# A gated attention block: the stacked query and key features kept in memory in the stacks' row order

## The chip, the cores and the metric

The kernel runs on one core of a Trainium2 chip. The time is the device time of one execution in microseconds (us), lower is better. A core has TensorE (PE, matrix products; PEld is its loading of weights), VectorE (DVE), ScalarE (ACT), GpSimd (POOL) and SyncE (SP). SP computes nothing here: it issues most of the transfers between the chip's DRAM and the on-chip memory of 128 partitions, which 16 DMA engines then carry out.

## What is computed

The reference is a gated block of two layers over x, 4 batches of 512 tokens of 256 features. The part that matters here is the attention of the second layer, 16 heads of 16 features each:

```python
q = (src @ Wq + bq).reshape(B, T, N_HEAD, HEAD_DIM)
k = (src @ Wk + bk).reshape(B, T, N_HEAD, HEAD_DIM)
v = (src @ Wv + bv).reshape(B, T, N_HEAD, HEAD_DIM)
scores = jnp.einsum('bqhd,bkhd->bhqk', q, k) * scale
probs = jax.nn.softmax(scores, axis=-1)
attn = jnp.einsum('bhqk,bkhd->bqhd', probs, v).reshape(B, T, D_MODEL)
```

Ahead of it stands a first layer without a softmax, behind it a mixture of four experts with a router, which picks one expert for each token. Inputs and outputs are float32.

## The kernel before

The attention is computed batch by batch. Its queries and keys come as features x tokens: four chunks j of 128 features (q in j = 0 and 1, k in j = 2 and 3), each 128 x 512. To reach float32 precision with a faster matmul form, each chunk is split in two parts: the high part is rounded (ACT, L585, counted by `hi_done`), the low part is the rest (DVE, L687, `lo_done`). Both lie in the tile `HL` (128 partitions x 4 chunks x 2 parts x 512).

A score needs high x high + low x high + high x low. Instead of three matmuls of 16 rows, the kernel stacks them in the rows of one: for a head, `QS` holds 48 rows (q high, q low, q high) and `KS` 48 rows (k high, k high, k low). Two heads of a pair stand at partitions 0 and 64 (c = 0 and 1, from the two chunks of a side). The rows have to move across partitions for this, so SP stores `HL` to `qk_dram` (`store_qk`, one transfer per chunk, L307) and loads it back in pieces of 16 rows (`load_stack`, L329 and L332): 12 loads for each group g of four heads, 6 to QS and 6 to KS. Group 0 of batch 0 comes from HL directly (`load_parts`).

The scores are computed twice. A first matmul (L888, `amax<-KS,QS`, 16 per group) only serves DVE's row maxima (L741). These are negated, split, transposed (`mT`, L750), moved through `m_dram` into rows 48 and 49 of QS (`move_maxima`, L338 and L341), and the second matmul (L900) over 50 rows yields the scores less their maximum, which ACT exponentiates (L593).

The order of work is written out by hand against a step counter u: 64 steps per batch, 16 per group, one score each. Maxima run 24 steps ahead of the scores, so that L888 for group g of a batch begins at step 16g - 24. The tables `BLOCKS`, `EVICT`, `VECTOR`, `QUEUE` and `GPSIMD` say at which step, relative to a batch, an engine takes on each other piece of work: the next batch's first layer and projections run beside the scores of the present one. SP has no clock: it walks its table in order and issues as soon as the waits of the entry permit. For SP an entry waits for: the part in HL (a store), all stores of the side's chunks (group 0's loads) and the scores that last used the rows (each group's loads), the transposed maxima and then their own store's landing (a move). SP also issues the tail's weight loads (FIRST_LAYERS and SECOND_LAYERS).

Semaphores rise by 16 per transfer: `stack_loaded[g]` counts a group's loads, `qk_stored[j]` a chunk's stores. PE waits for `stack_loaded` before the first L888 of each group (L882).

Of the kernel before, what the change touches and what calls it, by code (L numbers as in the profile page):

```python
# [14 lines left out]
def gated_block_kernel(nc, x, ctx, g_xattn, g_ffn, wq, bq, wk, bk, wv, bv, gqw, gkw, wo, bo,  # L15
# [23 lines left out]
    qk_dram = nc.dram_tensor("qk_dram", (4, 2, P, S), fp32, kind="Internal").ap()  # L39
# [6 lines left out]
    with es:  # L46
# [160 lines left out]

        def score_bank(u):

            return (sc + side)[u % 4] if u >= WIDE else sc[u % 2]  # L210
# [5 lines left out]
        def rows_of(c, n):  # L216
# [26 lines left out]
        QUEUE = {-117: ("load", 0), -42: ("store", 0), -39: ("store", 1), -37: ("store", 2), -36: ("stack", (0, "q")), -34: ("store", 3),  # L243
                 -31: ("stack", (0, "k")), -22: ("stack", (1,)), -6: ("stack", (2,)), 2: ("stack", (3,))}
# [40 lines left out]
        def sp_program(sp):  # L285
# [14 lines left out]
            def store_qk(b, j):  # L300

                if j == 0:

                    for g in range(G):
                        wait(sp, stack_loaded[g], b * 192)
                sp.wait_ge(lo_done, b * 4 + j + 1)
                sp.dma_start(qk_dram[j, :, :, :].rearrange("h p n -> p h n"), HL[:, j, :, :].bitcast(fp32)).then_inc(qk_stored[j], 16)  # L307
# [8 lines left out]
            def load_stack(b, g, sides="qk"):  # L316

                if g == 0:
                    for j in range(4)[2 * (sides == "k"):4 - 2 * (sides == "q")]:
                        sp.wait_ge(qk_stored[j], b * 16 + 16)  # L320
                elif b == 0:
                    for j in range(4):
                        sp.wait_ge(qk_stored[j], 16)
                wait(sp, sc_full, (b - 1) * UNITS + 16 * (g + 1))
                for c in range(2):
                    for i, (qpart, kpart) in enumerate(((0, 0), (1, 0), (0, 1))):
                        at = 64 * c + 16 * i
                        if "q" in sides:
                            sp.dma_start(QS[at:at + DH, 2 * g:2 * g + 2, :].bitcast(fp32), qk_dram[c, qpart, 32 * g:32 * g + 32, :].rearrange("(r d) n -> d r n", d=DH))\  # L329
                                .then_inc(stack_loaded[g], 16)  # L330
                        if "k" in sides:
                            sp.dma_start(KS[at:at + DH, 2 * g:2 * g + 2, :].bitcast(fp32), qk_dram[2 + c, kpart, 32 * g:32 * g + 32, :].rearrange("(r d) n -> d r n", d=DH))\  # L332
                                .then_inc(stack_loaded[g], 16)
# [44 lines left out]
            for j in range(4):  # L378
                store_qk(0, j)
# [16 lines left out]
            for u in range(BEGIN, END):  # L396
                for b, (what, i) in at(QUEUE, u):
                    if what == "load" and b > 1:
                        load_tokens(b)
                        load_context(b)  # L400
                    elif what == "store":
                        store_qk(b, i)
                    elif what == "stack":
                        if b > 0:
                            load_stack(b, *i)
                    elif what == "maxima":
                        move_maxima(b, i)
# [8 lines left out]
        def pool_program(pool):  # L416
# [85 lines left out]
            def split_early(w, part):  # L502
                n = (KD, NF)[w % 2] // 2
                whole, high, low = [t[:, part * n:(part + 1) * n, :] for t in expert_weights(w)]
                if (w, part) == EARLY[0][:2]:
                    pool.wait_ge(w_early, EARLY_LOADS * 16)
                    pool.wait_ge(pv_done, (B - 1) * 16)
                    for j in range(4):
                        pool.wait_ge(qk_stored[j], B * 16)
# [47 lines left out]
        def act_program(act):  # L557
# [7 lines left out]
            def side_work(task, i, b):  # L565
# [10 lines left out]
                elif task in "qk":  # L576
# [3 lines left out]
                    wait(act, qk_stored[j], b * 16)  # L580
# [233 lines left out]
        def pe_program(pe):  # L814
# [63 lines left out]
            def score_for_maxima(m):  # L878

                g, u, chunk, c = maximum_of(m)  # L880
                if m % 16 == 0:
                    pe.wait_ge(stack_loaded[g % G], g // G * 192 + 192)  # L882
# [442 lines left out]
```

## Time and profile before

| what | value |
|---|---|
| median of 3 runs | 566.42 us (565.59 to 569.97) |
| the profiled execution | 567.17 us, span 565.2 us |
| mean granted TensorE clock | 0.898 |
| PE, PEld busy | 84%, 49% of the span |
| DVE, ACT, POOL busy | 69%, 43%, 37% |
| stores of HL to qk_dram | 16 of 512 KB, 3.8 us from issue to landing |
| loads from qk_dram | 180 of 64 KB (90 to QS, 90 to KS), 3.2 us |
| DMA moved | 54.99 MB, mean 97 GB/s |

The profiled execution took 0.75 us more than the median. The attention's batches fill the span from about 56 to 374 us; routing and experts follow. [...]

### The profile page before, as it was taken

The numbers are of one execution on the slowest core, as the hardware profiler recorded it, in microseconds if no ns is written. First come the engines' busy times: TensorE is split into PE (matmuls) and PEld (weight loads), VectorE is DVE, ScalarE is ACT, GpSimd is POOL, SyncE is SP. The second block draws the span as 40 slices with busy tenths as digits, with TensorE's granted clock in tenths as the row PEclk, the third lists the DMA queues.
The fourth block names the chain that finished last, engine by engine and source line by source line (L and its number), as shares of the span: only waits on it lengthen the run. The fifth ranks groups of instructions, "written<-read, shape, count | busy, mean of one in ns | idle before, by whom it ended". The sixth has DMA issues, their size and how long they took to land. (4 is left out here: it accounts for less than half of the span.)

```text
span 565.2 us, 8313 instructions
## 1 busy us (share of the span) xinstructions
PE 473.2 (84%) x2535; PEld 275.1 (49%) x2535; DVE 390.6 (69%) x871; ACT 243.5 (43%) x483; POOL 207.4 (37%) x273
## 2 busy tenths in 40 slices
PE   3986999998999999999998689872399998988960
PEld 2634534343334344334343243231299888988960
DVE  4544579787678997678989869739955555554651
ACT  1111005655353654353656635583055554543630
POOL 4162102311004413404404429541545555555551
PEclk9979589997898997898999988797579999998995
DMA  7517550653184552362674770020101111111120
GB/s 228 144 54 221 166 83 3 225 179 87 38 131 98 189 205 56 100 116 54 152 225 115 180 161 2 2 77 1 65 29 56 58 63 44 59 41 54 59 54 18
DMA packets 40126, 54.99 MB, mean 97 GB/s; under 512 B 12685, under 2 KB 24475, under 8 KB 40092
## 3 DMA queue, kind: packets, MB, share of 16 engines
q1 hardware_dynamic: 34272, 38.37, 26.9%
q0 software_dynamic: 5328, 15.74, 8.6%
q10 hardware_dynamic: 492, 0.47, 0.3%
q8 instruction: 16, 0.26, 0.2%
q14 instruction: 18, 0.15, 0.1%
HBM read 36.73 MB, written 17.83 MB: 97 GB/s over the span
## 5 line engine op out<-in xcount | busy, mean ns | idle before, releaser
L741 DVE TENSOR_REDUCE mx<-amax 128x1 f32<-128x512 f32 x256 | 166.3, 677 | 47.3 <-PE amax L888 47.1
L593 ACT ACTIVATE probs<-sc 128x512 f32<-128x512 f32 x232 | 128.2, 596 | 160.0 <-PE sc L900 157.2
L888 PE MATMUL amax<-KS,QS 48*128 48x512 f32 x256 | 106.5, 497 | 12.4 <-DVE mx L741 6.1
L900 PE MATMUL sc<-QS,KS 50*128 50x512 f32 x232 | 93.0, 473 | 9.9 <-ACT probs L593 7.6
L900 PEld LDWEIGHTS sc<-QS,KS 50*128 50x128 f32 x232 | 37.4, 193 | 100.8 <-ACT probs L593 49.3
L888 PEld LDWEIGHTS amax<-KS,QS 48*128 48x128 f32 x256 | 42.1, 197 | 33.1 <-DVE mx L741 19.4
L1256 PE MATMUL amax<-W_hi,hid_hi 128*128 128x256 f32 x160 | 47.4, 296 | 4.6 <-DVE hid_lo L1156 4.3
L1256 PE MATMUL amax<-W_hi,hid_lo 128*128 128x256 f32 x160 | 46.0, 287 | 0.0
L1256 PE MATMUL amax<-W_lo,hid_hi 128*128 128x256 f32 x160 | 46.0, 287 | 0.0
L531 POOL TENSOR_TENSOR an<-av,rec 128x256 f32<-128x256 f32 x16 | 10.2, 637 | 91.1 <-DVE rec L730 91.0
L429 POOL TENSOR_SCALAR var_eps<-mv 128x4 f32<-128x4 f32 x12 | 2.8, 235 | 104.9 <-DVE mv L624 104.9
L912 PE MATMUL pv<-probs,V1b 128*32 128x512 f32 x256 | 39.6, 696 | 0.5 <-ACT probs L593 0.5
L1073 ACT ACTIVATE t_a<-sc,b_col 128x256 f32<-128x256 f32 x40 | 19.3, 484 | 44.4 <-PE sc L1246 44.4
L1012 POOL DMA_INDIRECT out_dram<-slot_z,ids_now x22 | 24.2, 1100 | 35.4 <-DVE slot_z L1196 32.0
L912 PE MATMUL pv<-probs,V1a 128*32 128x512 f32 x256 | 37.0, 651 | 0.2 <-DVE av L727 0.2
L1256 PEld LDWEIGHTS amax<-W_hi,hid_hi 128*128 128x128 f32 x160 | 31.3, 196 | 6.9 <-DVE hid_lo L1156 6.4
L826 PE MATMUL side<-xcT,w_first 128*128 128x512 f32 x52 | 33.6, 756 | 0.0
L1246 PE MATMUL sc<-slot_xT,W_hi 128*128 128x256 f32 x160 | 31.4, 292 | 1.5 <-DVE slot_xT L1150 1.5
L1256 PEld LDWEIGHTS amax<-W_lo,hid_hi 128*128 128x128 f32 x160 | 31.4, 196 | 0.0
L1256 PEld LDWEIGHTS amax<-W_hi,hid_lo 128*128 128x128 f32 x160 | 31.3, 196 | 0.0
L1156 DVE TENSOR_TENSOR hid_lo<-t_a,hid_hi 128x512 fp32r<-128x512 f32 x40 | 27.0, 689 | 6.0 <-ACT hid_hi L1074 5.4
L1246 PEld LDWEIGHTS sc<-slot_xT,W_hi 128*128 128x128 f32 x160 | 26.1, 200 | 1.9 <-issue 1.9
(223 smaller groups left out, 907.9 us busy)
## 6 DMA issues: line engine op xcount, KB each, us to landing
qk_dram<-HL SPq DMA_DIRECT2D x16, 512.0 KB, 3.8
QS<-qk_dram SPq DMA_DIRECT2D x90, 64.0 KB, 3.2
KS<-qk_dram SPq DMA_DIRECT2D x90, 64.0 KB, 3.2
W_sb<-in_L_ffn_W SPq DMA_DIRECT2D x8, 512.0 KB, 4.6
xc<-in_x SPq DMA_DIRECT2D x4, 512.0 KB, 3.4
xc<-in_ctx SPq DMA_DIRECT2D x4, 512.0 KB, 4.5
x_dram<-xc POOLq DMA_DIRECT2D x4, 512.0 KB, 3.5
res_dram<-t_a POOLq DMA_DIRECT2D x4, 512.0 KB, 3.9
```

The source lines that it names most:

```text
L531: nc.gpsimd.tensor_tensor(an[:, :, g % 2, :], av_v[:, :, 0:DH], rec[:, :].unsqueeze(2).broadcast_to([P, S // 32, DH]), ALU.mult).then_inc( ...
L593: nc.scalar.activation(probs[:, n % 8, c * 512:(c + 1) * 512], score_bank(u)[:, :], ACT.Exp, scale=SCALE).then_inc(exp_done, 1)
L741: nc.vector.reduce_max(mx[:, to:to + 1], amax[m % 3][:, :], AX.X).then_inc(max_done, 1)
L826: last = nc.tensor.matmul(bank[:, :], w[:, k, c * P:(c + 1) * P], src[:, k, :], start=(k == 0), stop=(k == KD - 1))
L888: nc.tensor.matmul(amax[m % 3][:, :], QS[rows, pair, chunk * P:(chunk + 1) * P], KS[rows, pair, :], start=True, stop=True).then_inc(A_full, 1)
L900: nc.tensor.matmul(score_bank(u)[:, :], KS[rows, pair, kc * P:(kc + 1) * P], QS[rows, pair, :], start=True, stop=True).then_inc(sc_full, 1)
L912: last = nc.tensor.matmul(pv[32 * hh:32 * hh + 32, :], V1[b % 2][:, kc, 8 * c + pair, :], probs[:, (2 * r + hh // 2) % 8, c * 512:(c + 1) ...
L1012: nc.gpsimd.indirect_dma_start(out_rows, bass.IndirectOffsetOnAxis(ap=ids_now[:, a:a + 1], axis=0), slot_z[:, a, :], None, bounds_check=NT ...
L1073: nc.scalar.activation(hid[:, q % 2, f % 2, :], hid_bank[f % 4], ACT.Relu, bias=bias)
L1156: nc.vector.tensor_tensor(low, hid[:, q % 2, :, :], high.bitcast(fp32), ALU.subtract).then_inc(hid_split, 1)
L1246: last = nc.tensor.matmul(hid_bank[f % 4], w, slot_xT[:, xp, k, :], start=((k, (xp, wp)) == steps[0]), stop=((k, (xp, wp)) == steps[-1]))
L1256: last = nc.tensor.matmul(amax[a][:, 0:D], (hid_hi, hid_lo)[xp][:, f, a * P:(a + 1) * P], w, start=(f == 0 and (xp, wp) == PARTS[0]), stop ...
```

## The change

`qk_dram` gets the row order of the stacks: for each chunk and each pair of heads, three slots of 16 rows, as they stand in QS or KS. A chunk is stored in three transfers instead of one, each of one part (the high part goes to two slots, the low part to one), and each waits only for its own part. In return a group's two sides are loaded with 48 rows per transfer, 4 loads per group instead of 12. In SP's table the stores stand at steps -43 to -34 instead of -42 to -34, group 1's loads at -23 instead of -22, and group 2's at -13 instead of -6. The counts of the waits follow.

```diff
-    qk_dram = nc.dram_tensor("qk_dram", (4, 2, P, S), fp32, kind="Internal").ap()
+    qk_dram = nc.dram_tensor("qk_dram", (4, H // 2, 3, DH, S), fp32, kind="Internal").ap()
...
+        def stacks_filled(g, b):
+
+            return (b * 4 + (0 if g else 8)) * 16 if b else 0
+
...
-        QUEUE = {-117: ("load", 0), -42: ("store", 0), -39: ("store", 1), -37: ("store", 2), -36: ("stack", (0, "q")), -34: ("store", 3),
-                 -31: ("stack", (0, "k")), -22: ("stack", (1,)), -6: ("stack", (2,)), 2: ("stack", (3,))}
+        QUEUE = {-117: ("load", 0), -43: ("store", (0, 0)), -42: ("store", (0, 1)), -40: ("store", (1, 0)), -39: ("store", (1, 1)), -38: ("store", (2, 0)),
+                 -37: ("store", (2, 1)), -36: ("stack", (0, "q")), -35: ("store", (3, 0)), -34: ("store", (3, 1)),
+                 -31: ("stack", (0, "k")), -23: ("stack", (1,)), -13: ("stack", (2,)), 2: ("stack", (3,))}
...
-                sp.wait_ge(lo_done, b * 4 + j + 1)
-                sp.dma_start(qk_dram[j, :, :, :].rearrange("h p n -> p h n"), HL[:, j, :, :].bitcast(fp32)).then_inc(qk_stored[j], 16)
+                sp.wait_ge((hi_done, lo_done)[part], b * 4 + j + 1)
+                for slot in (((0, 2), (1,)), ((0, 1), (2,)))[j // 2][part]:
+                    sp.dma_start(qk_dram[j, :, slot, :, :], HL[:, j, part, :].bitcast(fp32)).then_inc(qk_stored[j], 16)
...
-                for c in range(2):
-                    for i, (qpart, kpart) in enumerate(((0, 0), (1, 0), (0, 1))):
-                        at = 64 * c + 16 * i
-                        if "q" in sides:
-                            sp.dma_start(QS[at:at + DH, 2 * g:2 * g + 2, :].bitcast(fp32), qk_dram[c, qpart, 32 * g:32 * g + 32, :].rearrange("(r d) n -> d r n", d=DH))\
-                                .then_inc(stack_loaded[g], 16)
-                        if "k" in sides:
-                            sp.dma_start(KS[at:at + DH, 2 * g:2 * g + 2, :].bitcast(fp32), qk_dram[2 + c, kpart, 32 * g:32 * g + 32, :].rearrange("(r d) n -> d r n", d=DH))\
-                                .then_inc(stack_loaded[g], 16)
+                for side_of, to, first in (("q", QS, 0), ("k", KS, 2)):
+                    for c in range(2):
+                        if side_of in sides:
+                            sp.dma_start(to[64 * c:64 * c + 3 * DH, 2 * g:2 * g + 2, :].bitcast(fp32),
+                                         qk_dram[first + c, 2 * g:2 * g + 2, :, :, :].rearrange("r i d n -> (i d) r n")).then_inc(stack_loaded[g], 16)
```

The instructions of PE, DVE, ACT and POOL stay in their order. SP's queue changes; the first place is group 0 of batch 1, from the first store of the batch's chunks to the loads of KS. A row names the transfer's destination and source and the destination's shape. Before:

```order
L307 DMA qk_dram<-HL 128x2x512
L338 DMA m_dram<-mT 4x32x32
L341 DMA QS<-m_dram 2x2x512 x2
L307 DMA qk_dram<-HL 128x2x512 x2
L329 DMA QS<-qk_dram 16x2x512 x6
L384 DMA W_sb<-in_L_ffn_W 128x1024
L307 DMA qk_dram<-HL 128x2x512
L332 DMA KS<-qk_dram 16x2x512 x6
```

With the change:

```order
L313 DMA qk_dram<-HL 8x16x512 x3
L340 DMA m_dram<-mT 4x32x32
L343 DMA QS<-m_dram 2x2x512 x2
L313 DMA qk_dram<-HL 8x16x512 x6
L334 DMA QS<-qk_dram 48x2x512 x2
L387 DMA W_sb<-in_L_ffn_W 128x1024
L313 DMA qk_dram<-HL 8x16x512 x3
L334 DMA KS<-qk_dram 48x2x512 x2
```

The sequence is the same; each store became three, with a destination of 8x16x512, and six loads became two. The second place is SP's queue in batch 3, from the move of the old batch's last maxima (L338) to the load after group 3's. With the change:

```order
L340 DMA m_dram<-mT 4x32x32
L343 DMA QS<-m_dram 2x2x512 x2
L334 DMA QS<-qk_dram 48x2x512 x2
L334 DMA KS<-qk_dram 48x2x512 x2
L397 DMA xcT<-in_L_ffn_W 128x4x256
L334 DMA QS<-qk_dram 48x2x512 x2
L334 DMA KS<-qk_dram 48x2x512 x2
L340 DMA m_dram<-mT 4x32x32
L343 DMA QS<-m_dram 2x2x512 x2
L397 DMA oC<-in_L_ffn_W 128x4x256
```

Before, group 1's twelve loads stand ahead of the weight load xcT, the move of group 0's maxima and the weight load oC come next, and the 24 loads of groups 2 and 3 only after those. Now group 2's four loads stand ahead of that move, and group 3's four follow the oC load.

## Rows read from the trace of the kernel before

**Rows 1.** The page, busy time of each engine over the span:

```profile
PE 473.2 (84%) x2535; PEld 275.1 (49%) x2535; DVE 390.6 (69%) x871; ACT 243.5 (43%) x483; POOL 207.4 (37%) x273
```

**Rows 2.** Busy us by stage; then granted clock, DMA share, GB/s:

```profile
100.00:180.00 80.00, 75.86 (x355) 30.35 (x352) 61.71 (x128) 38.64 (x73) 14.51 (x22) 0.91 0.51 127
180.00:265.00 85.00, 82.03 (x379) 34.36 (x377) 68.94 (x154) 40.91 (x77) 24.45 (x37) 0.90 0.42 120
265.00:365.00 100.00, 87.47 (x438) 33.21 (x440) 87.03 (x178) 55.43 (x102) 41.21 (x43) 0.93 0.49 123
```

**Rows 3.** Waits by engine and line: us in total, times, longest us:

```profile
PE amax L888 <- DMA KS<-qk_dram: 5.6, 3, 3.6
PEld sc L900 <- DMA QS<-m_dram: 5.0, 4, 1.5
```

**Rows 4.** Timeline of PE, L888: start, duration, operation, [idle before, releaser]:

```profile
78.42 0.50 PE L888 MATMUL amax<-KS,QS 48*128 48x512 f32 x2
...
130.96 0.50 PE L888 MATMUL amax<-KS,QS 48*128 48x512 f32 x2 [1.79 <-DMA KS<-qk_dram]
...
212.33 0.79 PE L888 MATMUL amax<-KS,QS 48*128 48x512 f32 x2
...
296.18 0.50 PE L888 MATMUL amax<-KS,QS 48*128 48x512 f32 x1
...
326.31 0.50 PE L888 MATMUL amax<-KS,QS 48*128 48x512 f32 x2 [3.58 <-DMA KS<-qk_dram]
```

**Rows 5.** Timeline of SP's queue, batch 1, group 0 (start, duration of issuing):

```profile
107.28 0.37 SPq L307 DMA_DIRECT2D qk_dram<-HL  x1
...
115.00 1.39 SPq L307 DMA_DIRECT2D qk_dram<-HL  x2
...
121.22 0.43 SPq L307 DMA_DIRECT2D qk_dram<-HL  x1
126.54 2.64 SPq L332 DMA_DIRECT2D KS<-qk_dram  x6
```

**Rows 6.** Timeline of SP's queue, batch 2, group 0:

```profile
194.02 0.55 SPq L338 DMA_DIRECT2D m_dram<-mT  x1
...
197.28 1.39 SPq L307 DMA_DIRECT2D qk_dram<-HL  x2
...
203.15 0.41 SPq L307 DMA_DIRECT2D qk_dram<-HL  x1
206.05 2.64 SPq L332 DMA_DIRECT2D KS<-qk_dram  x6
```

**Rows 7.** Timeline of SP's queue, batch 3, first store of chunk 1:

```profile
282.12 0.39 SPq L307 DMA_DIRECT2D qk_dram<-HL  x1
```

**Rows 8.** Short stretches: stores; backlogged 16-row loads; maxima's store; 2x2x512 load:

```profile
199.00:200.80 1.80, 1.80 (x13) 1.06 (x16) 1.50 (x4) 1.33 (x3) 0.00 (x0) 1.00 1.01 381
162.00:170.00 8.00, 7.55 (x44) 3.63 (x43) 6.99 (x14) 4.25 (x8) 0.31 (x1) 1.00 1.10 130
175.50:175.90 0.40, 0.40 (x8) 0.00 (x0) 0.40 (x1) 0.00 (x0) 0.40 (x1) 0.50 0.26 39
177.75:177.85 0.10, 0.10 (x2) 0.07 (x2) 0.10 (x1) 0.10 (x1) 0.00 (x0) 1.00 0.13 41
```

**Rows 9.** Transfers to and from qk_dram, whole span:

```profile
DMA to landing us min/median/max: 2.0/3.2/5.9
```

**Rows 10.** Timeline of SP's queue, batch 0, the four stores:

```profile
52.81 3.32 SPq L307 DMA_DIRECT2D qk_dram<-HL  x4
```

**Rows 11.** Timeline of SP's queue, batch 3, after the last of groups 2 and 3:

```profile
326.67 0.43 SPq L394 DMA_DIRECT2D oC<-in_L_ffn_W  x1
```

**Rows 12.** Stretches without matmuls and behind them (columns as in rows 2):

```profile
49.70:54.80 5.10, 0.00 (x0) 0.00 (x0) 2.26 (x10) 0.55 (x1) 1.47 (x3) 0.91 0.66 165
54.80:74.20 19.40, 18.53 (x44) 9.30 (x44) 10.92 (x23) 1.37 (x4) 3.23 (x4) 0.50 0.58 180
326.90:330.30 3.40, 3.40 (x13) 1.38 (x12) 1.24 (x2) 0.60 (x1) 1.19 (x1) 0.51 1.09 146
```

More of the change, by code:

```diff
@@ L298, in load_context, with store_qk @@
                 sp.dma_start(cin[:, :, :], ctx[b, :, :].rearrange("(t p) d -> p t d", p=P)).then_inc(c_loaded, 16)
-            def store_qk(b, j):
-                if j == 0:
+            def store_qk(b, j, part):
+                if j == 0 and part == 0:
                     for g in range(G):
-                        wait(sp, stack_loaded[g], b * 192)
-                sp.wait_ge(lo_done, b * 4 + j + 1)
-                sp.dma_start(qk_dram[j, :, :, :].rearrange("h p n -> p h n"), HL[:, j, :, :].bitcast(fp32)).then_inc(qk_stored[j], 16)
+                        wait(sp, stack_loaded[g], stacks_filled(g, b))
+                sp.wait_ge((hi_done, lo_done)[part], b * 4 + j + 1)
+                for slot in (((0, 2), (1,)), ((0, 1), (2,)))[j // 2][part]:
+                    sp.dma_start(qk_dram[j, :, slot, :, :], HL[:, j, part, :].bitcast(fp32)).then_inc(qk_stored[j], 16)
             def load_parts(side_of, c, r):
@@ L319, in load_stack @@
                     for j in range(4)[2 * (sides == "k"):4 - 2 * (sides == "q")]:
-                        sp.wait_ge(qk_stored[j], b * 16 + 16)
+                        sp.wait_ge(qk_stored[j], b * 48 + 48)
                 elif b == 0:
                     for j in range(4):
-                        sp.wait_ge(qk_stored[j], 16)
+                        sp.wait_ge(qk_stored[j], 48)
                 wait(sp, sc_full, (b - 1) * UNITS + 16 * (g + 1))
-                for c in range(2):
-                    for i, (qpart, kpart) in enumerate(((0, 0), (1, 0), (0, 1))):
-                        at = 64 * c + 16 * i
-                        if "q" in sides:
-                            sp.dma_start(QS[at:at + DH, 2 * g:2 * g + 2, :].bitcast(fp32), qk_dram[c, qpart, 32 * g:32 * g + 32, :].rearrange("(r d) n -> d r n", d=DH))\
-                                .then_inc(stack_loaded[g], 16)
-                        if "k" in sides:
-                            sp.dma_start(KS[at:at + DH, 2 * g:2 * g + 2, :].bitcast(fp32), qk_dram[2 + c, kpart, 32 * g:32 * g + 32, :].rearrange("(r d) n -> d r n", d=DH))\
-                                .then_inc(stack_loaded[g], 16)
+                for side_of, to, first in (("q", QS, 0), ("k", KS, 2)):
[3 more added lines that the diff above has]
+                                         qk_dram[first + c, 2 * g:2 * g + 2, :, :, :].rearrange("r i d n -> (i d) r n")).then_inc(stack_loaded[g], 16)
             def move_maxima(b, g):
@@ L378, in sp_program @@
             for j in range(4):
-                store_qk(0, j)
+                for part in range(2):
+                    store_qk(0, j, part)
             for g in range(1, G):
@@ L401, in sp_program @@
                     elif what == "store":
-                        store_qk(b, i)
+                        store_qk(b, *i)
                     elif what == "stack":
@@ L508, in split_early @@
                     for j in range(4):
-                        pool.wait_ge(qk_stored[j], B * 16)
+                        pool.wait_ge(qk_stored[j], B * 48)
                 nc.gpsimd.tensor_copy(high, whole).then_inc(early_split, 1)
@@ L579, in side_work @@
                     act.wait_ge(qk_full, b * 4 + j + 1)
-                    wait(act, qk_stored[j], b * 16)
+                    wait(act, qk_stored[j], b * 48)
                     if b == 1:
@@ L881, in score_for_maxima @@
                 if m % 16 == 0:
-                    pe.wait_ge(stack_loaded[g % G], g // G * 192 + 192)
+                    pe.wait_ge(stack_loaded[g % G], stacks_filled(g % G, g // G + 1))
                 if m == 8:
```

## The prediction

> **What bounds the kernel now.** First the busy shares and the table of stages: over the span PE is busy 84%, DVE 69%, the rest less [rows 1], but in the attention stages, where the change is, PE is busy 95 to 97% from 100 to 265 us and 87% after it, with DVE at 87% there [rows 2]. PE takes its instructions in order, so a wait of PE in these stages is added to the end almost whole. Then the list of waits: PE's matmuls for the maxima (L888) waited 5.6 us in three places for the stacks to be loaded, and the weight loads of the score matmuls 5.0 us for the moved maxima [rows 3]. The timeline places the three: 1.8 us at group 0 of batch 1, 3.6 us at group 2 of batch 3, and the rest, 0.2 us, between them [rows 3, 4]. No wait stands at group 0 of batches 2 and 3 (212.3 and 296.2 us) nor at group 1 of batch 0 (78.4 us) [rows 4]. Then SP's queue: for group 0 it runs store, moved maxima, two stores, six loads, store, six loads, and the last six wait until the last store has landed [rows 5, 6, 7].
>
> **What one transfer costs.** A store of all 128 rows to a destination whose outermost dimension is 128 keeps all DMA engines busy (share 1.01) at 381 GB/s, 24 GB/s per engine. The maxima's store has 128 rows at its source too, but its destination is 4x32x32, and the share is 0.26: four of 16 engines. A load of 2x2x512 shows 0.13: two [rows 8]. The number of engines follows the smaller outermost count. The changed stores are 8x16x512, so I take eight engines. [...]
>
> So one store of one part (128 x 512 x 4 B = 262 KB) takes 262/(8 x 23.8) = 1.38 us of eight engines, where the whole store of 524 KB took 1.38 us of sixteen. Per batch that is 12 x 1.38 = 16.6 us against 4 x 1.38 = 5.5 us, on the same engines that each other transfer needs. From above the price is bounded by the backlogged loads of 16 rows, which keep every engine busy and move only 130 GB/s [rows 8]: 262/130 = 2.02 us. From below, if all 16 engines took part, 0.69 us. Issuing doesn't set the pace: the maxima's store takes 0.55 us to issue [rows 6], and 12 x 0.55 is 6.6 us. I take 1.38, since the store is nearest to the full-height row in all but the number of engines.
>
> [...]
>
> **Loads of 48 rows** go to three times the rows in one transfer. Backlogged 16-row loads take 66/130 = 0.50 us each, four to six of them for each stack side; a 48-row load of 197 KB takes 0.52 us at 381 GB/s, and at worst 1.5 us at 130. Issue shrinks from 12 x 0.44 = 5.3 us to 4 x 0.44 = 1.8 us per group (six take 2.64 us) [rows 5]. For groups 1 to 3 this and the earlier places in the queue are pure relief. Group 2's loads stand ahead of the maxima's move now; their wait, for scores of step -16, ends before the maxima of step -8 exist, so nothing is held up by it. The other engines' instructions are the same.
>
> **The chain of group 0** in batches 1 to 3, worked out for each. It begins with the first store of chunk 1, which follows the move of the maxima. That move's own store stands behind chunk 0's stores in the queue: three at 1.38 in place of one at 1.38 delay it by 2.8 us; the high parts start about 1.3 us sooner, since they no longer wait for the low part (SP waited for the low part until 107.3 in batch 1 [rows 5]). I take 1.5 us. Then come six stores (8.3 us), the two Q loads (1.0), the weights' 524 KB in batches 1 and 3 (1.4), and three stores (4.1). Last the fixed part: batch 2's last store was issued at 203.15 and the loads that wait for it at 206.05, which is 2.9 us, of which 1.38 are data: 1.5 of latency [rows 6]. To this add 0.45 for the second load's issue and 2.3 to its landing (the least is 2.0, the median 3.2 [rows 9]): 4.25 in all.
> - Batch 1: 115.0 + 1.5 + 8.3 + 1.0 + 1.4 + 4.1 + 4.25 = 135.6. PE is there at 131.0 - 1.8 = 129.2 [rows 4, 5]: a wait of 6.4 us, 4.6 more than now.
> - Batch 2: 197.3 + 1.5 + 8.3 + 1.0 + 4.1 + 4.25 = 216.5, PE at 212.3: 4.2 us [rows 4, 6].
> - Batch 3: 282.1 + 1.5 + 8.3 + 1.0 + 1.4 + 4.1 + 4.25 = 302.7, PE at 296.2: 6.5 us [rows 4, 7].
>
> Together +15.3 us. Behind the waiting matmul stand all of PE's scores, so ACT and DVE run dry with it.
>
> **Batch 0** has the same twelve stores, but room: issued from 52.8 on [rows 10], 16.6 us of data and the 4.25 of latency end at 73.7, plus 0.9 for two more loads' issue 74.6, and PE comes at 78.4. Cost nothing, the cover being PE's projections; at 2.02 us per store it would be 82.3 and cost 3.9 us.
>
> **What is won.** In batch 3 the loads of groups 2 and 3, 24 in a row, ended at 326.7 [rows 11]; now group 2's four stand ahead of the maxima of group 0 and group 1 takes four issues. The 3.6 and 0.2 us go. After the 3.6 us the clock was granted at 0.51 for 3.4 us with PE busy throughout [rows 12], so another 1.7 us go: -5.5 us. The next thing late there would be the moved maxima, whose waits stay.
>
> **The clock.** New waits of 4 to 6 us bring low clock behind them: after 5.1 us without a matmul the clock stood at 0.50 for 19.4 us, after 3.6 us for 3.4 us [rows 12]. [...] That is between 1.7 and 9.7 us for each of three waits. Batches 1 and 2 have low stretches near there already, which can't be lost twice, so I take 2 us each, near the lower end: +6.
>
> **The sum** against the profiled execution's own 567.2 us: + 15.3 - 5.5 + 6 = 583.0. The median of the runs is 0.8 us lower, so I forecast 582.2 us. The case's own range is 570 (waits shorter by 2 us each, clock left out) to 591 (clock at 5 us each).
>
> **Rivals.**
> - All 16 engines take part in the stores. Then a part costs 0.69 us, the chain of group 0 ends no later than now, the 1.8 us of batch 1 go as well, and the time is 567.2 - 5.5 - 1.8 - 0.8 = 559. For it: a destination row of 16x512 is contiguous, and could be cut elsewhere. Against it: the 0.26 of the maxima's store. It decides from the point where 12 stores and the other transfers fit into the 22 us between chunk 0's first store and PE's arrival (107.3 to 129.2): 8.3 us do, 16.6 don't.
> [...]
> - The waits come shorter than worked out, by 4 to 5 us in each batch, since the high parts are issued early and the DMAs overlap better; with the 5.5 won the time stays at 566.
> - Not that the change does nothing: the fewer loads are there in SP's order.
>
> **Chances.** Eight engines near 190 GB/s: 0.60. Near 130 GB/s: 0.15. All 16: 0.13. Shorter waits, no change: 0.12. Faster by over 1% (under 560.8; 1% is about what a measurement of this kernel tells from no change) is the case of 16 engines: 0.13. Within 1%: 0.14, the last case and the low end of the first. Slower: the rest, 0.73. The range 561 to 606 leaves out the 16-engine case (0.13) and half of that of 130 GB/s (0.07).
>
> **What would show it.** The DMA share while only stores run: 0.5 for eight engines, 1.0 for sixteen; and GB/s near 190, or near 130. PE's L888 waiting for KS<-qk_dram at group 0 of batches 1 to 3 for 4 to 7 us each, and nowhere else. 48 stores and 60 loads in place of 16 and 180; the loads' landing at 2 to 3 us. Clock 0.5 in the stretches behind the waits. I am wrong if the share is 1.0 with stores alone, or if PE's total wait for the stacks stays under 6 us.

## The result, and the profile after

The changed kernel takes 601.72 us (median of ten runs, 595.47 to 610.77), the kernel before beside it 568.38 us (ten runs, 562.95 to 574.62). The ratio is 1.059, with a 95% interval of 1.054 to 1.064: slower, by about 33 us where 16 were forecast. Medians here are over all runs, while ratios leave out the runs over 1.5% above the fastest of their kernel, so that the two can differ by up to 1%. The profiled execution took 597.39 us. The page of the changed kernel has, against [rows 1]:

```profile
span 595.3 us, 8225 instructions
...
PE 470.6 (79%) x2535; PEld 273.1 (46%) x2535; DVE 391.9 (66%) x871; ACT 243.4 (41%) x483; POOL 207.6 (35%) x273
...
L891 PE MATMUL amax<-KS,QS 48*128 48x512 f32 x256 | 108.3, 512 | 42.5 <-DMA KS<-qk_dram 36.4
...
qk_dram<-HL SPq DMA_DIRECT2D x48, 256.0 KB
QS<-qk_dram SPq DMA_DIRECT2D x30, 192.0 KB, 3.7
KS<-qk_dram SPq DMA_DIRECT2D x30, 192.0 KB, 4.5
```

PE's busy time has hardly changed (473.2 us before, 470.6 now), and the span is 30.1 us longer: the loss is idle time of PE. The group of L891 (L888 before) tells what it waited for. There are 48 stores where there were 16. A load of 48 rows lands 3.7 to 4.5 us after its issue. The list of waits of the changed kernel has, against the 5.6 us of [rows 3] (us in total, times, longest us):

```profile
PE amax L891 <- DMA KS<-qk_dram: 36.4, 4, 13.1
```

The timeline of PE places them (start, duration, operation, [idle before, releaser]); it answers to [rows 4]:

```profile
75.94 0.50 PE L891 MATMUL amax<-KS,QS 48*128 48x512 f32 x2 [2.22 <-DMA KS<-qk_dram]
...
87.04 0.49 PE L903 MATMUL sc<-QS,KS 50*128 50x512 f32 x1 [1.75 <-DMA QS<-m_dram]
...
141.01 0.80 PE L891 MATMUL amax<-KS,QS 48*128 48x512 f32 x2 [10.68 <-DMA KS<-qk_dram]
...
232.72 0.80 PE L891 MATMUL amax<-KS,QS 48*128 48x512 f32 x2 [10.47 <-DMA KS<-qk_dram]
...
326.16 0.80 PE L891 MATMUL amax<-KS,QS 48*128 48x512 f32 x2 [13.08 <-DMA KS<-qk_dram]
```

At group 0 of batches 1, 2 and 3 PE stood still for 10.7, 10.5 and 13.1 us, where 6.4, 4.2 and 6.5 were forecast and 1.8, 0 and 0 stood before. Batch 0 has 2.2 us for the stacks of group 1 and 1.8 us for the moved maxima, where nothing was forecast.

With these rows and [rows 4] the 30.1 us can be followed stage by stage, as differences of starts (after less before):

| stage | us |
|---|---|
| start to group 1 of batch 0 (75.94 against 78.42) | -2.5 |
| from there to PE's arrival at batch 1, group 0 (130.33 against 129.17) | +3.6 |
| wait there (10.68 against 1.79) | +8.9 |
| to the arrival at batch 2, group 0 | -0.1 |
| wait there | +10.5 |
| to the arrival at batch 3, group 0 | -3.5 |
| wait there | +13.1 |
| from there to the end | +0.1 |

The first row isn't the change's doing. It is there ahead of all that was changed: SP begins with group 0's loads from HL to QS at 38.0 us here and at 40.3 in the kernel before, and a second profiled execution of the changed kernel (further down) has them at 36.7.

The timeline of SP's queue in the changed kernel (start, duration of issuing), against [rows 5, 6, 7]; the first two rows are batch 0:

```profile
75.91 0.54 SPq L340 DMA_DIRECT2D m_dram<-mT  x1
84.26 1.33 SPq L343 DMA_DIRECT2D QS<-m_dram  x2
...
107.58 1.97 SPq L313 DMA_DIRECT2D qk_dram<-HL  x3
111.06 0.52 SPq L340 DMA_DIRECT2D m_dram<-mT  x1
...
118.86 6.14 SPq L313 DMA_DIRECT2D qk_dram<-HL  x6
126.24 1.38 SPq L334 DMA_DIRECT2D QS<-qk_dram  x2
...
137.19 0.78 SPq L334 DMA_DIRECT2D KS<-qk_dram  x2
...
203.44 0.52 SPq L340 DMA_DIRECT2D m_dram<-mT  x1
...
210.98 6.67 SPq L313 DMA_DIRECT2D qk_dram<-HL  x6
...
228.57 0.79 SPq L334 DMA_DIRECT2D KS<-qk_dram  x2
...
295.36 0.52 SPq L340 DMA_DIRECT2D m_dram<-mT  x1
...
303.32 4.97 SPq L313 DMA_DIRECT2D qk_dram<-HL  x5
...
322.11 0.78 SPq L334 DMA_DIRECT2D KS<-qk_dram  x2
```

And stretches of the changed kernel, with the columns of [rows 2]: backlogged 48-row loads, the queue between two bursts, the first two microseconds behind the issue of the second, the stores that follow, stores alone, and two stretches at the lower clock (granted 0.50; 1.00 is full speed):

```profile
71.00:80.00 9.00, 6.42 (x16) 2.15 (x15) 7.21 (x15) 0.00 (x0) 0.00 (x0) 0.84 1.06 190
116.50:119.90 3.40, 3.40 (x21) 1.43 (x21) 2.63 (x6) 1.88 (x4) 0.00 (x0) 1.00 0.03 7
118.90:120.00 1.10, 1.10 (x9) 0.49 (x6) 0.65 (x2) 0.32 (x1) 0.00 (x0) 1.00 0.05 15
120.00:121.00 1.00, 1.00 (x6) 0.87 (x6) 0.97 (x5) 0.76 (x2) 0.00 (x0) 1.00 0.45 51
121.00:127.00 6.00, 5.55 (x32) 2.60 (x30) 5.23 (x13) 3.00 (x6) 1.47 (x3) 1.00 0.51 180
132.50:136.00 3.50, 0.00 (x0) 0.00 (x0) 0.12 (x1) 0.00 (x0) 0.00 (x0) 0.50 0.51 199
223.90:237.50 13.60, 4.78 (x19) 1.92 (x19) 2.50 (x6) 1.28 (x3) 0.35 (x1) 0.50 0.47 138
326.20:343.30 17.10, 16.23 (x61) 4.96 (x63) 10.82 (x20) 7.11 (x13) 6.40 (x9) 0.50 0.65 137
```

With stores alone the DMA share is 0.51 at 199 GB/s: eight engines of 16. That is the price forecast (199 against 190 GB/s). The smaller outermost count, which the prediction had read from the shares of 0.26 and 0.13 in [rows 8], gives the eight of this trace. At 2.02 us per store some 130 GB/s would show, and that is out: the eight engines ran at 199/8 = 25 GB/s each, no less than sixteen do in [rows 8] (381/16 = 24).

So the kind of loss was as forecast, and its size twice that. Two questions were left for the chip: whether the eight engines are the whole cause, or the loads of 48 rows and their new places share it; and why the waits are 4.3 to 6.6 us longer than the sum said.

### The profile page after: what moved, and what is told of

It reads as the page before. It is cut to its first block and busy times, and to the rows that moved or that the text cites. A ratio compares the mean times of both kernels' runs of the same rounds, so it can differ in the third digit from the quotient of the medians.

```text
span 595.3 us, 8225 instructions
## 1 busy us (share of the span) xinstructions
PE 470.6 (79%) x2535; PEld 273.1 (46%) x2535; DVE 391.9 (66%) x871; ACT 243.4 (41%) x483; POOL 207.6 (35%) x273
## 5 line engine op out<-in xcount | busy, mean ns | idle before, releaser
L891 PE MATMUL amax<-KS,QS 48*128 48x512 f32 x256 | 108.3, 512 | 42.5 <-DMA KS<-qk_dram 36.4
L903 PE MATMUL sc<-QS,KS 50*128 50x512 f32 x232 | 95.2, 483 | 11.7 <-ACT probs L596 8.6
L903 PEld LDWEIGHTS sc<-QS,KS 50*128 50x128 f32 x232 | 38.7, 198 | 105.7 <-issue 50.9
L891 PEld LDWEIGHTS amax<-KS,QS 48*128 48x128 f32 x256 | 43.2, 204 | 61.6 <-DMA KS<-qk_dram 38.2
L915 PE MATMUL pv<-probs,V1a 128*32 128x512 f32 x256 | 39.8, 698 | 0.0
L829 PE MATMUL side<-xcT,w_first 128*128 128x512 f32 x52 | 30.7, 697 | 0.0
```

Source lines behind the costliest of these rows:

```text
L829: last = nc.tensor.matmul(bank[:, :], w[:, k, c * P:(c + 1) * P], src[:, k, :], start=(k == 0), stop=(k == KD - 1))
L891: nc.tensor.matmul(amax[m % 3][:, :], QS[rows, pair, chunk * P:(chunk + 1) * P], KS[rows, pair, :], start=True, stop=True).then_inc(A_full, 1)
L903: nc.tensor.matmul(score_bank(u)[:, :], KS[rows, pair, kc * P:(kc + 1) * P], QS[rows, pair, :], start=True, stop=True).then_inc(sc_full, 1)
L915: last = nc.tensor.matmul(pv[32 * hh:32 * hh + 32, :], V1[b % 2][:, kc, 8 * c + pair, :], probs[:, (2 * r + hh // 2) % 8, c * 512:(c + 1) ...
```

## The experiments

Unless it is said otherwise, medians and ratios are against the kernel before on the same chip, run in between. That kernel's own median was 567.91 us beside the first four, 568.64 beside the next four and 566.53 beside the last four.

### The same stores over 16 engines

The three slots of a feature now stand together and the feature outside them, so that a store's destination is 128 separate rows at one stride; loads, counts and places as in the change.

```diff
-    qk_dram = nc.dram_tensor("qk_dram", (4, H // 2, 3, DH, S), fp32, kind="Internal").ap()
+    qk_dram = nc.dram_tensor("qk_dram", (4, H // 2, DH, 3, S), fp32, kind="Internal").ap()
...
-    sp.dma_start(qk_dram[j, :, slot, :, :], HL[:, j, part, :].bitcast(fp32))
+    sp.dma_start(qk_dram[j, :, :, slot, :].rearrange("r d n -> (r d) n"), HL[:, j, part, :].bitcast(fp32))
```

> The changed kernel with one thing altered: the rows of a stack lie in memory as (feature, slot) instead of (slot, feature), so that a slot's store has a destination of 128 rows at one stride instead of 8x16. Same 12 stores per batch, same bytes, same 4 loads of 48 rows, same places in the queue. Theory 1 (stores with an outermost count of 8 run on 8 engines, and this alone makes group 0's stacks late): DMA share near 1.0 while stores run, PE waits for the stacks fall from 36 us to under 3 us, and the time is about 560 us (ratio to before 0.98 to 0.995). Theory 2 (the 50% more stored bytes and the 48-row loads, which moved near 200 GB/s, are to blame): the waits stay above 15 us and the time above 585 us. Theory 3 (the new places in the queue are to blame): as the changed kernel, about 600 us.

Measured: 571.66 us (563.44 to 580.63, ten runs), ratio 1.003 (0.997 to 1.010). A stretch of stores alone (columns of [rows 2]), then PE's waits at group 0 of batches 1 and 3 from its timeline:

```profile
51.00:56.00 5.00, 4.39 (x12) 2.04 (x11) 3.73 (x8) 1.38 (x4) 3.23 (x4) 0.50 0.97 370
```

```profile
128.68 0.51 PE L891 MATMUL amax<-KS,QS 48*128 48x512 f32 x2 [3.27 <-DMA KS<-qk_dram]
...
289.78 0.50 PE L891 MATMUL amax<-KS,QS 48*128 48x512 f32 x2 [1.76 <-DMA KS<-qk_dram]
```

The share is 0.97 where eight engines gave 0.51, with the same bytes and the same twelve stores, and 30 us of the 33 are gone; batch 2 has no wait. This is the change with one property turned round, so the eight engines are the cause. But the gain hoped for does not come either: 571.7, not 560. The rival of 16 engines in the prediction was 12 us too low; 5.0 us of that are waits for the stacks (3.3 and 1.8 us above) where it gave none. Against the trace of the kernel before, two more stretches are longer: 53.9 us in place of 50.7 from group 1 of batch 0 to PE's arrival at batch 1, and 272.9 in place of 269.0 from group 0 of batch 3 to the end, though the 3.8 us of waits in there are gone. Both have a stretch at the lower clock in them, which is shown further down.

### The same with eight stores

One copy of the high part by itself, and its other copy with the low part in one transfer of 128 x 1024 per chunk, over 16 engines (8 stores per batch in place of 12).

```diff
-    for slot in (((0, 2), (1,)), ((0, 1), (2,)))[j // 2][part]:
-        sp.dma_start(qk_dram[j, :, :, slot, :].rearrange("r d n -> (r d) n"), HL[:, j, part, :].bitcast(fp32))
+    first = 2 * (j < 2) if part == 0 else j // 2
+    sp.dma_start(qk_dram[j, :, :, first:first + 1 + part, :].rearrange("r d i n -> (r d) i n"), HL[:, j, 0:1 + part, :].bitcast(fp32))
```

> As the kernel with (feature, slot) rows, and the high part's second copy and the low part go in one transfer of 128 rows with 4 KB runs, so 8 stores per batch instead of 12 with the same bytes. Theory 1: with sixteen engines the stores are not the bound any more; equal to the kernel with 12 stores within 0.5%, about 560 us. A rival, that the number of stores costs issue time on the path of group 0, expects it 2 to 4 us faster than that one. Theory 2 expects above 585 us as well.

Measured: 570.92 us (565.57 to 574.61, four runs), ratio 1.015 (1.004 to 1.026), against 571.66 with twelve. The waits for the stacks were 4.9 us (5.0 with twelve). Over 16 engines four stores fewer are worth nothing that these runs can measure.

### Eight engines alone, in the kernel before

The kernel before, each chunk stored as its two parts, to a tensor padded to 17 rows per pair, so that the destination is 8x16x512. Then the same split without the padding, as 128 rows. Loads, places and all else as before.

```diff
-    sp.dma_start(qk_dram[j, :, :, :].rearrange("h p n -> p h n"), HL[:, j, :, :].bitcast(fp32)).then_inc(qk_stored[j], 16)
+    for part in range(2):
+        sp.dma_start(qk_dram[j, part, :, 0:DH, :], HL[:, j, part, :].bitcast(fp32)).then_inc(qk_stored[j], 16)
```

> The kernel before (its 12 loads of 16 rows, its places in the queue, its 2 MB of stores per batch), with each chunk's store cut in its two parts and the destination padded by a row after each 16, so that it is 8x16x512 and cannot be merged. Theory 1: 8 stores x 1.38 = 11 us of eight engines per batch instead of 5.5: the share is 0.5 while only stores run, group 0 of batches 1 to 3 waits 4 to 8 us each, and the time is 578 to 590 us. Theories 2 and 3: as before, 568 us within 1%.

> The control of the padded one: the same cut in two stores per chunk, without the padding, so that the destination is 128 rows at one stride. All theories expect the time of before within 0.5% (568 us); if it is slower by over 1%, the number of stores costs something by itself, and the padded kernel has to be read against this one.

Measured: 596.31 us (589.73 to 598.15, four runs), ratio 1.055 (1.041 to 1.069), padded; 564.60 us (560.41 to 579.36, ten runs), ratio 1.002 (0.996 to 1.008), unpadded. The timeline of PE in the padded one (L889 is the maxima's matmul, L901 the scores'):

```profile
86.78 0.79 PE L901 MATMUL sc<-QS,KS 50*128 50x512 f32 x1 [4.44 <-DMA QS<-m_dram]
...
140.68 0.80 PE L889 MATMUL amax<-KS,QS 48*128 48x512 f32 x2 [5.27 <-DMA KS<-qk_dram]
...
229.79 0.80 PE L889 MATMUL amax<-KS,QS 48*128 48x512 f32 x2 [6.01 <-DMA KS<-qk_dram]
...
319.90 0.80 PE L889 MATMUL amax<-KS,QS 48*128 48x512 f32 x2 [8.24 <-DMA KS<-qk_dram]
```

Nothing of the change is in this kernel but the eight engines, and it loses 28 us of the 33, more than the 10 to 22 that were expected. The split alone loses nothing. The two losses aren't made up alike, however. With eight stores per batch, not twelve, the waits at group 0 are 5.3, 6.0 and 8.2 us, 17.7 us more than before, where the change has 32.5. Another 12.6 us are in batch 0 (63.3 us in place of 50.7 from group 1 to PE's arrival at batch 1), where the change has 3.6: PE waits 4.4 us for the moved maxima, behind 36 loads and late stores, and the clock is 0.50 from 85.8 to 106.1 us.

### Four stores fewer

The changed kernel, from batch 1 on without the second copy of each doubled part (8 stores per batch; the stacks keep stale rows there).

```diff
-    for slot in (((0, 2), (1,)), ((0, 1), (2,)))[j // 2][part]:
+    for slot in (((0, 2), (1,)), ((0, 1), (2,)))[j // 2][part][0:1 + (b == 0)]:
```

> The changed kernel; from batch 1 on the second copy of each chunk's doubled part is left out (8 stores per batch in place of 12, so the stacks hold stale rows there; batch 0 is unchanged). Theory A (the waits are made of store data, 1.38 us of eight engines for each): the chain of group 0 loses four stores, 5.5 us, so the three waits of 12 to 13 us become 6 to 8 us, the total of the waits for KS falls from 36 to about 20 us and the time to 575 to 583. Theory B (the waits are made of what comes once per burst: its slow first microsecond, the landing, the issue behind it): the waits shrink by under 2 us each and the time stays at 594 to 600.

Measured: 589.57 us (576.73 to 595.12, five runs), ratio 1.033 (1.019 to 1.047). PE's timeline at group 0 of batches 1 to 3:

```profile
137.95 0.80 PE L891 MATMUL amax<-KS,QS 48*128 48x512 f32 x2 [5.64 <-DMA KS<-qk_dram]
...
225.51 0.80 PE L891 MATMUL amax<-KS,QS 48*128 48x512 f32 x2 [6.20 <-DMA KS<-qk_dram]
...
314.90 0.80 PE L891 MATMUL amax<-KS,QS 48*128 48x512 f32 x2 [7.64 <-DMA KS<-qk_dram]
```

The waits fall from 10.7, 10.5 and 13.1 us to 5.6, 6.2 and 7.6: by 5.0, 4.3 and 5.4 us for four stores each, 1.2 us per store where 1.38 was reckoned. All waits for the stacks come to 20.0 us, as expected, and the median stays above the 575 to 583 us that were. The waits are made of store data in good part; what comes once per burst is not what shrank. And the waits agree to 0.6 us with those of the padded kernel above, which also has eight stores of eight engines per batch but loads of 16 rows in the old order. How the rows are loaded matters little for the wait at group 0 (0.2 to 1.0 us in the experiment with loads of 16 rows below); how many eight-engine stores stand ahead of it matters most.

### The move of the maxima ahead of chunk 0's stores

```diff
-    QUEUE = {-117: ("load", 0), -43: ("store", (0, 0)), -42: ("store", (0, 1)), -40: ("store", (1, 0)), ...
+    QUEUE = {-117: ("load", 0), -40: ("store", (1, 0)), ...
...
+    if i == (1, 0):
+        store_qk(b, 0, 0)
+        store_qk(b, 0, 1)
     store_qk(b, *i)
```

Beside it the changed kernel was run once more.

> The changed kernel once more, beside the three that follow on the same chip. Nothing differs, so 598 to 604 is expected by each theory; the waits for KS at group 0 of batches 1 to 3 at 11 to 14 us each.

> The changed kernel with chunk 0's three stores issued behind the move of the maxima, in place of ahead of it. Theory A (the transfers of eight engines are the limit from chunk 0's first store to the last one): the move's own store lands in about 2 to 3 us in place of 6.5, its wait falls, but the 4.1 us of stores come back behind it, so the wait at group 0 stays within 2 us of 12 and the time within 4 us of 601. Theory B (the delayed move is what makes the waits 12 us and not 6): the waits at group 0 fall to 8 to 9 us each and the time to 585 to 592.

Measured: 603.79 us (600.39 to 609.66), the changed kernel 602.00 us (598.51 to 604.34), five runs each. SP's queue in batch 1, and PE's wait there:

```profile
111.11 0.56 SPq L340 DMA_DIRECT2D m_dram<-mT  x1
113.09 1.26 SPq L343 DMA_DIRECT2D QS<-m_dram  x2
114.53 10.63 SPq L313 DMA_DIRECT2D qk_dram<-HL  x9
125.92 1.55 SPq L334 DMA_DIRECT2D QS<-qk_dram  x2
```

```profile
141.46 0.80 PE L894 MATMUL amax<-KS,QS 48*128 48x512 f32 x2 [11.07 <-DMA KS<-qk_dram]
```

The move's second half is now issued 2.0 us behind the first (113.09 - 111.11), where the changed kernel took 6.5 (117.51 - 111.06). It doesn't help: nine stores follow at once in place of six, the Q loads are issued at 125.9 against 126.2, and PE waits 11.1 us against 10.7 (9.5 and 12.5 us in batches 2 and 3). The 4.5 us won on the move are spent again on three stores behind it, at 1.38 us 4.1. It does not follow that the engines are busy from the first store to the last: in the changed kernel they stand all but idle between chunk 0's stores and the next (share 0.03 from 116.5 to 119.9 us, above), since SP holds the next stores back until the move's second half is issued. Here the same idle time lies ahead of all nine stores, so either order has it.

### The loads cut back to 16 rows

```diff
-    sp.dma_start(to[64 * c:64 * c + 3 * DH, 2 * g:2 * g + 2, :].bitcast(fp32),
-                 qk_dram[first + c, 2 * g:2 * g + 2, :, :, :].rearrange("r i d n -> (i d) r n"))
+    for i in range(3):
+        sp.dma_start(to[64 * c + DH * i:64 * c + DH * i + DH, 2 * g:2 * g + 2, :].bitcast(fp32),
+                     qk_dram[first + c, 2 * g:2 * g + 2, i, :, :].rearrange("r d n -> d r n"))
```

> The changed kernel with each load of 48 rows cut back into three of 16 rows (12 loads per head group, the same bytes from the same rows, at the same places in the queue); the twelve stores stay. Theory A (the stores of eight engines are the whole loss and the taller loads are worth their issues, some 1.8 us in each chain of group 0 and 6 us of transfers in batch 0): the total wait for KS rises from 36 to 40 to 44 us, the time to 605 to 612. Theory B (a load of 48 rows takes three times as long as one of 16, and lands later): waits and time stay or fall, 596 to 602.

Measured: 612.40 us (606.58 to 618.33, five runs) beside 602.00 of the changed kernel; the ranges don't overlap. The waits for the stacks rose from 37.5 to 41.7 us, 2.0 of it in batch 0. The issues of this kernel's loads to QS, with KB each and the median us to landing (those to KS land in 2.2):

```profile
QS<-qk_dram SPq DMA_DIRECT2D x90, 64.0 KB, 2.3
```

A load of 16 rows lands in 2.3 us, one of 48 in 3.7 to 4.5 us; three of the first are still the worse bargain, by 10 us in this kernel. The taller loads are a real gain. They move 190 GB/s when backlogged (71 to 80 us above) against 130 of 16 rows [rows 8]: 1.0 us per load of 197 KB, not the 0.52 us that was forecast from the full-height row.

### Places in the queue

The kernel before with only the new places (-23 and -13), and the changed kernel with the old ones (-22 and -6).

```diff
-                 -31: ("stack", (0, "k")), -22: ("stack", (1,)), -6: ("stack", (2,)), 2: ("stack", (3,))}
+                 -31: ("stack", (0, "k")), -23: ("stack", (1,)), -13: ("stack", (2,)), 2: ("stack", (3,))}
```

> The kernel before with the loads of groups 1 and 2 at their new places (steps -23 and -13), and nothing else. Theory A (the 5.5 us that I counted as won belong to the places in the queue, not to the 48-row loads): the waits for KS at group 2 of batch 3 (3.6 us) go, and the time is 2 to 5 us under the kernel before. Theory B (24 loads of 16 rows in a row are slow wherever they stand): the maxima of group 0 now wait behind 24 loads, PE's wait for QS<-m_dram grows by 3 us or more in batches 1 to 3 and the time is the same or up to 6 us longer.

> The changed kernel with the loads of groups 1 and 2 back at their old places in SP's queue (steps -22 and -6 in place of -23 and -13). Theory A (the early place of group 2 is pure relief and costs nothing): the wait at group 2 of batch 3 comes back in part, 0 to 2 us since it takes 4 issues instead of 12, the waits at group 0 stay at 12 to 13 us, time 600 to 604. Theory B (the early loads stand in the way of other transfers): the waits or gaps after group 0 shrink and the time falls by 3 us or more, to 598 or less.

Measured: 571.97 us (566.19 to 574.97, five runs), ratio 1.016 (1.005 to 1.028), the new places alone; 605.55 us (598.52 to 611.45, five runs), the old ones in the changed kernel. In the first no wait for the stacks is left at group 2 of batch 3, but this stands on PE:

```profile
320.28 0.79 PE L900 MATMUL sc<-QS,KS 50*128 50x512 f32 x1 [5.56 <-DMA QS<-m_dram]
```

The 3.6 us of [rows 4] have become 5.6 us for the moved maxima of group 0, whose move SP now walks to behind 24 loads of 16 rows. The places alone win nothing: in the kernel before they trade one wait for another. In the changed kernel the old places were no better (605.6 against 601.7 and 602.0, ranges overlapping), though in the trace its waits for the stacks are 31.0 us and not 36.4; where that went isn't shown.

### Batch 0

The changed kernel, where in batch 0 groups 2 and 3 are loaded behind the first and second move of the maxima, not ahead of both.

```diff
-            for g in range(1, G):
-                load_stack(0, g)
+            load_stack(0, 1)
...
                         move_maxima(b, i)
+                        if b == 0 and i < 2:
+                            load_stack(0, i + 2)
```

> The changed kernel; in batch 0 alone the loads of groups 2 and 3 are issued after the first and the second move of the maxima, in place of before the first. Theory A (in batch 0 the moved maxima lost 3.6 us behind 12 loads that take 1.0 us each, and ACT ran dry): the maxima's store is issued some 5 us earlier than its landing allowed before, QS<-m_dram at about 79 to 80 us in place of 84.3, groups 2 and 3 start 3 to 4 us earlier against group 1, and the time is 3 to 5 us below the changed kernel's, about 597. Theory B (the 3.6 us are the low clock behind the stores' wait, whatever stands in the queue): no difference, 601.

Measured: 598.83 us (596.11 to 601.90, five runs). SP's queue in batch 0:

```profile
74.02 0.54 SPq L340 DMA_DIRECT2D m_dram<-mT  x1
75.97 1.32 SPq L343 DMA_DIRECT2D QS<-m_dram  x2
```

The move's halves are 2.0 us apart, where the changed kernel had 8.4 us (75.91 to 84.26). From group 1's first matmul of the maxima to group 2's it is 13.8 us (74.7 to 88.5), against 17.9 (75.9 to 93.8) in the changed kernel and 14.3 in the one before. In the time 3 us are too little to be certain of: the ranges overlap.

It looks as if the 3.6 us of the table's second row were the move behind 12 loads, as was expected. Other traces speak against it. Over 16 engines the move isn't late (72.02 to 74.13 us, 2.1 us) and PE waits for no maxima there, and yet these two matmuls are 17.5 us apart; it is the same with eight stores over 16 engines (17.5) and in the last version below (17.4). What those three share with the changed kernel is a stretch of 6.8 us at the lower clock, soon after group 1 has begun. This run and the kernel before have none. The first experiment's stretch, the changed kernel's, and the whole way from group 1 to group 2 in this run:

```profile
75.20:82.00 6.80, 6.80 (x15) 4.22 (x15) 3.73 (x6) 0.00 (x0) 0.00 (x0) 0.50 0.01 2
...
77.10:83.90 6.80, 6.45 (x14) 3.26 (x14) 4.95 (x9) 0.00 (x0) 0.00 (x0) 0.50 0.93 160
...
74.70:88.50 13.80, 12.13 (x52) 5.96 (x52) 12.46 (x26) 4.50 (x9) 0.57 (x2) 1.00 0.30 59
```

PE was busy in nearly all of the 6.8 us, at half the clock, which costs up to 3.4 us. So the low clock, which the other theory had named, accounts for most of the 3.6 us, and the late move for little (17.9 against 17.5 us). What brings this stretch on isn't shown: in the last version the loads stand behind the moves, as in this run, and it comes all the same.

### A version put together from what costs nothing

Stores over 16 engines, loads of 48 rows, batch 0 as above, and each load of group 0 waits only for its own chunk.

```diff
-                if g == 0:
-                    for j in range(4)[2 * (sides == "k"):4 - 2 * (sides == "q")]:
-                        sp.wait_ge(qk_stored[j], b * 48 + 48)
...
+                            if g == 0:
+                                sp.wait_ge(qk_stored[first + c], b * 48 + 48)
```

> A version put together from the parts that cost nothing: the stores to 128 separate rows (16 engines), the 48-row loads, each load of a stack side waiting for its own chunk's stores alone, and in batch 0 the loads of groups 2 and 3 behind the first and the second move of the maxima. Theory A (what is left between the version with 16 engines and the kernel before is batch 0's late move, 3 us, and the waits for KS, 5 us): waits for KS 2 to 4 us, time 4 to 6 us below that version, 564 to 568, so the same as the kernel before or 1% faster. Theory B (the granted clock gives back what the waits cost): 568 to 574.

Measured: 570.72 us (565.84 to 581.48, six runs), ratio 1.015 (0.998 to 1.032). The waits on PE for stacks and maxima fell to 4.2 and 0.8 us in the profiled execution (581.5 us, the longest of the six), and the time stayed. No version found beats the kernel before by more than can be measured.

## Why the prediction was right in kind and wrong in size

**What bounds the kernel**: right. The three waits at group 0 are 32.5 us longer and the span 30.1, as the table by stages shows.

**Eight engines, 1.38 us per store**: right. Share 0.51, 199 GB/s (1.32 us per store); four stores fewer shortened the waits by 4.3 to 5.4 us.

**The chain of group 0**: this is the step that failed, in three terms. The two rows of the kernel before that it needs (the issue of the move's first half in batches 1 and 3) are

```profile
109.94 0.55 SPq L338 DMA_DIRECT2D m_dram<-mT  x1
...
278.85 0.55 SPq L338 DMA_DIRECT2D m_dram<-mT  x1
```

| from | to | batch 1 | batch 2 | batch 3 | forecast |
|---|---|---|---|---|---|
| move's first half | first store behind it, more than before | +2.7 | +4.3 | +4.7 | +1.5 |
| that store's issue | issue of the K loads | 18.3 | 17.6 | 18.8 | 16.3, 14.9, 16.3 |
| issue of the K loads | PE goes on | 3.8 | 4.2 | 4.1 | 2.75 |

The first term: I had reckoned 2.8 us for the move's store behind three stores and then taken off 1.3 us for the high parts' earlier start. In batch 1 nothing of the 1.3 came (111.06 to 118.86 is 7.8 us, 109.94 to 115.00 in [rows 5] was 5.1). In batches 2 and 3 the 2.8 us were too few besides. There the one store before was long done when the move came and held up nothing (194.02 to 197.28 in [rows 6], 3.3 us), so that all three stores count, 3 x 1.38 = 4.1 us, and not the two that are new. The experiment with the move first shows that this term can't be bought off by itself, since the same data then stand behind the move.

The second: I let the data begin with the issue. They don't. In 118.9 to 120 us the share is 0.05, in the next microsecond the engines move 51 GB/s, and the stores come near their full rate only from about 121 us, 2.1 us behind the issue of 118.86. From 121 to 136.7 the eight engines are then busy without a gap, 15.7 us against the 14.8 of the sum (8.3 + 1.0 + 1.4 + 4.1); at the 190 GB/s of backlogged 48-row loads the two Q loads alone carry 1.0 us more than reckoned, which closes that gap. The prediction had a single store's 1.5 us for both ends of the chain together; here it is 2.1 us at the start and 0.5 us (136.7 to 137.19) at the end.

The third: a load of 48 rows has 1.0 us of data, not 0.52, and two stand there.

For batch 1 the three make 1.2 + 2.0 + 1.1 = 4.3 us, which is the whole of 10.7 - 6.4. For batch 2 it is 2.8 + 2.7 + 1.4 = 6.9 (measured excess 6.3), for batch 3 3.2 + 2.5 + 1.3 = 7.0 (6.6).

**Batch 0 costs nothing**: wrong, by 3.6 us. I had costed the stacks of group 1 (forecast at 74.6, PE there at 78.4) and counted the clock only behind the waits of batches 1 to 3. The 3.6 us are for the most part a stretch of 6.8 us at the lower clock, whose cause stays open. I had also left out that the move of the first maxima stands behind all 12 loads in SP's queue; PE waited 1.8 us for it. The stacks were late too, by 2.2 us, against a PE that came earlier.

**The gain of 5.5 us in batch 3**: the wait of 3.6 us did go, but the stretch from group 0 to the end is as long as before (269.1 against 269.0 us). From group 0 to group 1 PE took 18.2 us where it took 13.7 before, at a clock of 0.50 for 17.1 us, from 326.2 to 343.3; the kernel before had 1.00 there and 3.4 us at 0.51 behind its own wait [rows 12]. From group 1 to group 2, without the wait, it took 12.4 us where it took 16.5. So the gain came, and the low clock took it back. It isn't the length of the wait that brings it: over 16 engines, behind a wait of 1.8 us, there is this (from 290.2 us), and 18.0 us from group 0 to group 1:

```profile
290.20:307.30 17.10, 16.23 (x63) 4.54 (x60) 11.12 (x21) 7.44 (x14) 6.58 (x9) 0.50 0.59 128
```

The experiment with the new places alone shows that with loads of 16 rows the places only turn the 3.6 us into another wait.

**The clock, +6 us**: in sum it didn't come. In batch 3 and batch 0 it cost something, as said; in batch 2 it went the other way. This is the kernel before:

```profile
217.70:231.40 13.70, 13.70 (x46) 5.86 (x45) 7.32 (x17) 2.77 (x5) 3.74 (x6) 0.50 0.32 98
```

There 13.7 us at half clock were all PE work. In the changed kernel the low stretch of batch 2 (223.9 to 237.5 us) holds only 4.8 us of PE work, the rest lies inside the wait. Less work at half speed fits a way from batch 2 to batch 3 that is 3.5 us shorter. I had said that a low stretch can't be lost twice, but added 2 us there all the same.

**The sum again**: forecast +15.3 for waits, -5.5, +6, together 15.8 us. Measured: +32.5 for the three waits, +3.6 in batch 0, -2.5 ahead of it, -3.5 between batches 2 and 3: 30.1 us.

**The rivals**: 16 engines give 571.7 us, not 559, by the first experiment. For the chance of 0.15 on stores near 130 GB/s (2.02 us each) the 130 is the rate of loads to 16 rows; no run shows it for a store, and the stores of eight engines moved 199 GB/s. Shorter waits were the wrong way round. Of the signs set beforehand the share of 0.5, the counts and the three waits at group 0 came out; that they would be nowhere else (2.2 us stood in batch 0), the waits' size of 4 to 7 us and the loads' landing in 2 to 3 us (3.7 to 4.5 measured) did not.

What stays open: why the versions over 16 engines aren't faster than the kernel before, though their loads are better. In the first one's trace their gains are given back at the lower clock in batch 0 (3.2 us) and in batch 3 (3.8 us), and what sets these stretches no run shows. The granted clock goes with differences larger than this in one and the same kernel: of nine runs of the kernel before, one at a mean clock of 0.914 took 556.3 us, one at 0.874 took 571.4.

## What to carry to other kernels

Before a tensor in DRAM is laid out anew, look at the outermost size that the destination of each store then has, and count the bytes per engine of all stores in the chain that someone waits for: here a layout which saved two thirds of the loads halved the engines of the stores (8x16x512, share 0.51), and a like order with 128 outermost rows didn't (share 0.97). When a chain of transfers is summed, look for the time from a burst's issue to near its full rate: the burst of six eight-engine stores in batch 1 took 2.1 us to get there, those of batches 2 and 3 about 2.5 us, and the six over 16 engines 1.0 us (377 GB/s from 113.0 us, issued at 112.04). A short transfer that stands behind a burst was late by about the whole of it: the move's second half came 4.2 to 4.6 us later behind three eight-engine stores than with none ahead, and they have 3 x 1.38 = 4.1 us of data. Read what a low clock costs from the PE work inside the low stretch (4.8 us in the 13.6 us of batch 2), not from its length, and before a loss is put down to a late transfer, look for the same loss in a trace in which that transfer is on time.

## What the runs showed of the hardware beyond that

- A burst of eight-engine stores starts slowly: in batch 1 share 0.05 in the first 1.1 us behind the issue, 51 GB/s in the next microsecond, then 180 GB/s (121 to 127 us). Stores alone moved 199 GB/s.
- At full share, backlogged loads to 16 rows moved 130 GB/s [rows 8] and loads to 48 rows 190 GB/s (share 1.06), where stores from 128 rows moved 370 to 381 GB/s over 16 engines.
- A small transfer is held up by what was issued ahead of it: the move of the maxima let its second half go after 2.0 us with no store or load ahead, after 6.2 to 6.6 us behind three eight-engine stores, and after 8.4 us behind 12 loads of 48 rows.
- Issuing eight-engine stores back to back takes SP longer: six took 6.1 us in batch 1 of the changed kernel, and 3.15 us in the version over 16 engines.
- How long the clock stays at its lower level doesn't follow the wait ahead: it was 17.1 us with PE at work behind a wait of 13.1 us, and 17.1 us behind one of 1.8 us.
